# A gated graph network on one core: the first batch's preparation is rebuilt

## The chip, the cores and the metric

One Trainium2 chip, one of its cores. The metric is the device time of one execution in microseconds. One execution was profiled: its span runs from its first to its last instruction, and its own device time is given beside it.

## The reference

The input `x` is (128, 128, 128): 128 graphs of 128 nodes with 128 features. `adj` is (128, 128, 128) of integers. Cut to what matters:

```python
def _gru_cell(inp, h, w_ih, w_hh, b_ih, b_hh):
    gi = inp @ w_ih.T + b_ih
    gh = h @ w_hh.T + b_hh
    i_r, i_z, i_n = jnp.split(gi, 3, axis=-1)
    h_r, h_z, h_n = jnp.split(gh, 3, axis=-1)
    r = jax.nn.sigmoid(i_r + h_r)
    z = jax.nn.sigmoid(i_z + h_z)
    n = jnp.tanh(i_n + r * h_n)
    return (1.0 - z) * n + z * h

h = relu(layernorm(x))                 # over the features, no gain or bias
A = (adj != 0)
for i in range(3):                     # NUM_LAYERS
    m = einsum('bnd,de->bne', h, weight[i])
    aggr = einsum('bst,bsd->btd', A, m)
    h = _gru_cell(aggr, h, w_ih, w_hh, b_ih, b_hh)
return x + h
```

## The kernel before

**Tiles and steps.** Four graphs are one tile (128 partitions by 512 columns), four tiles one batch, and there are 8 batches. A batch takes 12 steps (3 layers by 4 tiles, the tile changing fastest), so there are 96 steps in all. `layer_tile(t)` gives layer and tile of a step. Each matrix of fp32 accuracy is held as two fp16 parts, hi and lo, so each `product` is three matmuls of 512 columns (L274 to L276).

**One step on TensorE** (`slot` of `pe`): the r product of the aggregate, the z product of the hidden state, the aggregation of the next step's tile (`aggregate`, eight matmuls of 128 columns, L287), the z product of the aggregate, the next step's r product of the hidden state (`hidden_r`), this step's n product of the aggregate, and the next step's n product of the hidden state (`hidden_n`). That is six products and one aggregation. `hidden_r` of layer 0 waits for `first_T_ready`, the landing of a transposed tile; the n product of the aggregate waits for `rgh_ready`.

**The other engines in a step.** ScalarE takes the sigmoid of r (L405), the hi part of the last step's new state (L413, `hT`), the hi part of the next aggregate (L389), the sigmoid of z (L420) and the tanh of n (L423). VectorE makes n_ps times (z - 1) (L552), the new state h (L559, which waits for GpSimd's `p_ready`), r times the hidden n product (L567, `rgh_ready`) and the lo part of the aggregate (L511). GpSimd makes the lo part of the new state (L669, `lo_ready`) and z times h (L685, `p_ready`). SyncE turns each new state into node-major form by a DMA transpose (L220), turns each normalised input tile (`turn_first`, L213), and issues all loads and stores. Each engine's instructions run in the order in which the program has them, so the order written out by hand decides who waits.

**Preparing a tile for layer 0.** VectorE: `bn_stats` (L475) and `bn_aggr` (L482). GpSimd: rstd by two small instructions (L646, L648). VectorE: shift (L488). ScalarE: four normalising activations into the PSUM tile `normed_ps` (L372), and the hi part (L379). VectorE: the lo part (L493). SyncE: the transpose into `hT`. GpSimd: `h32`, the sum of the two transposed parts (L652). The adjacency tile becomes fp16 on VectorE or GpSimd. In the loop all this is spread over the steps by tables (`STATS_AT`, `NORM_AT` and so on). For the first batch it stands ahead of step 0, tile after tile. ScalarE's and VectorE's waits on `first_lo_ready` and `first_hi_ready` let one tile at a time into `normed_ps`.

**Weights.** Each layer's `weight` is folded into `w_ih` by one fp32 matmul (`fold`, L336) into `fold_ps`, of two banks, and split into parts `wgi` (L438, L594). `w_hh` is split directly (L433, L594).

Of the kernel before, what the change touches and what calls it, by code (L numbers as in the profile page):

```python
# [14 lines left out]
LEAD = 8  # L15
EPS = 1e-5
# [3 lines left out]
W_AT, WIH_AT, WHH_AT, BIAS_AT = 0, LAYERS * P, (LAYERS + GATES) * P, (LAYERS + 2 * GATES) * P  # L20
PACKED = BIAS_AT + 2 * GATES
# [16 lines left out]

XT_LOAD_AT = (1, 2, 3, 4)
# [6 lines left out]
def due(at, kind, b, t, ahead=1):  # L46

    for j, slot in enumerate(at):
        if slot is not None and (t - slot) % STEPS == 0:
            new = b + ((t - slot) // STEPS + ahead)  # L50

            if kind == BODY or (ahead <= new and new < BATCHES):
                return new, j
    return None
# [18 lines left out]
def gnn_program(nc, x, x_t, adj, packed, out):  # L73
# [10 lines left out]
    with ExitStack() as ctx:  # L84
# [44 lines left out]
        normed_ps = psum("normed_ps", [TILE])  # L129
        fold_ps = psum("fold_ps", [2, TILE])  # L130
# [7 lines left out]
        whh_loaded, wih_loaded = sem("whh_loaded"), sem("wih_loaded")  # L138
# [20 lines left out]

        w_made, halves_made = sem("w_made"), sem("halves_made")  # L160
# [6 lines left out]
        def half_n(part):  # L167

            return (n_ps[:, (STEPS - 1) % 2, :] if part == 0 else normed_ps)[:, half(part)]
# [28 lines left out]
        def _(sp):  # L198
# [33 lines left out]
            def slot(kind, b, t):  # L232
# [9 lines left out]
                if live(kind, t - 1) and not last_layer(t - 1):  # L242
                    turn(b, t - 1)
# [3 lines left out]
            for j in (0, 1):  # L247
                load_x(0, j)
                load_adj(0, j)
            for j in (2, 3):  # L250
                load_x(0, j)
            for j in (2, 3):
                load_adj(0, j)
            for j in range(TILES):
                turn_first(0, j)
# [4 lines left out]
            with sp.Fori(0, batches - 2) as b:  # L260
                for t in range(LEAD, LEAD + STEPS):
                    slot(BODY, b, t)
# [7 lines left out]
        def _(pe):  # L270
# [39 lines left out]
            def slot(kind, b, t):  # L310
# [7 lines left out]
                if live(kind, t + 1):  # L318
                    aggregate(b, t + 1)
                if live(kind, t):  # L320
                    product(z_ps[:, :], wgi[:, l], agg, 1, first=False).then_inc(z_made, 1)
                if live(kind, t + 1):
                    hidden_r(b, t + 1)
# [5 lines left out]
                elif live(kind, t):  # L329
                    pe.wait_ge(rgh_ready, steps_to(b, t))  # L330
                    product(n_ps[:, t % 2, :], wgi[:, l], agg, 2, first=False, onto=True).then_inc(n_made, 1)
                if live(kind, t + 1):
                    hidden_n(kind, b, t + 1)

            def fold(l):
                nc.tensor.matmul(fold_ps[:, l % 2, 0:GATES * P], w_raw[:, W_AT + l * P:W_AT + (l + 1) * P],  # L336
                                 w_raw[:, WIH_AT:WIH_AT + GATES * P], start=True, stop=True).then_inc(w_folded, 1)
# [12 lines left out]
            for t in range(1, TILES - 1):  # L350
                slot(HEAD, 0, t)
            pe.wait_ge(wlo_ready, 3)
            slot(HEAD, 0, TILES - 1)
# [3 lines left out]
            for t in range(2 * TILES - 1, LEAD):  # L357
                slot(HEAD, 0, t)
            with pe.Fori(0, batches - 2) as b:
                for t in range(LEAD, LEAD + STEPS):  # L360
# [5 lines left out]
        def _(act):  # L366
            def norm(b, j, q):
                if q == 0:
                    act.wait_ge(shift_ready, tiles_to(b, j))
                    wait(act, first_lo_ready, tiles_to(b, j - 1))  # L370
                cols = slice(q * P, (q + 1) * P)
                done = nc.scalar.activation(normed_ps[:, cols], x_nat[:, j, cols], ACT.Relu,  # L372
                                            bias=shift[:, j, q:q + 1], scale=rstd[:, j, q:q + 1])
# [3 lines left out]
            def first_hi(b, j):  # L377
                act.wait_ge(normed_ready, tiles_to(b, j))
                nc.scalar.activation(nat[:, 0, j, 0, :], normed_ps[:, :], ACT.Copy).then_inc(first_hi_ready, 1)  # L379

            def norm_all(j):
                act.wait_ge(x_loaded[j], 16)
                for q in range(QUAD):
                    norm(0, j, q)
                first_hi(0, j)

            def agg_hi(b, t):
                act.wait_ge(agg_made, steps_to(b, t))
                nc.scalar.activation(aggT[:, t % 2, 0, :], agg_ps[:, :], ACT.Copy).then_inc(agg_hi_ready, 1)  # L389

# [11 lines left out]
            def slot(kind, b, t):  # L402
                if live(kind, t):
                    act.wait_ge(r_made, steps_to(b, t))
                    nc.scalar.activation(r_buf[:, t % 2, :], r_ps[:, :], ACT.Sigmoid,  # L405
                                         bias=bias_rz[:, 0:1], scale=1 / WSCALE).then_inc(r_ready, 1)
                for q in (1, 3):
                    if new := due(NORM_AT[q], kind, b, t):
                        norm(*new, q)
                if live(kind, t - 1) and not last_layer(t - 1):  # L410
                    l, j = layer_tile(t - 1)
                    act.wait_ge(h_ready, steps_to(b, t - 1))
                    nc.scalar.activation(hT[:, l + 1, j, 0, :], h32[:, l + 1, j, :], ACT.Copy).then_inc(hi_ready, 1)  # L413
# [4 lines left out]
                elif live(kind, t):  # L418
                    act.wait_ge(z_made, steps_to(b, t))
                    nc.scalar.activation(z_buf[:, t % 2, :], z_ps[:, :], ACT.Sigmoid,  # L420
                                         bias=bias_rz[:, 1:2], scale=1 / WSCALE).then_inc(z_ready, 1)
                    act.wait_ge(n_made, steps_to(b, t))
                    nc.scalar.activation(n_ps[:, t % 2, :], n_ps[:, t % 2, :], ACT.Tanh,  # L423
                                         bias=bias_in, scale=1 / WSCALE).then_inc(n_ready, 1)
                for q in (0, 2):
                    if new := due(NORM_AT[q], kind, b, t):
                        norm(*new, q)
# [30 lines left out]
            with act.Fori(0, batches - 2) as b:
                for t in range(LEAD, LEAD + STEPS):
# [9 lines left out]
        def _(dve):  # L469
            def half_moments(b, j, part):  # L470

                if part == 0:
                    dve.wait_ge(x_loaded[j], loads_to(b))
# [11 lines left out]
            def negated(b, j):  # L485
# [257 lines left out]
```

## Time and profile before

| what | value |
|---|---|
| median of 3 runs | 445.27 us (444.99 to 445.51) |
| the profiled execution's own time | 444.83 us |
| its span | 442.7 us |
| TensorE matmul busy | 424.3 us, 96% |
| VectorE, ScalarE, GpSimd busy | 77%, 78%, 75% |
| DMA engines' share on the main queue | 54.5% |

The first part of the page gives each engine's busy time; its strip of 40 slices shows TensorE at 9 or more tenths in all slices but the first three and the last. So the time outside the first 30 us and the last 6 us is steady, and a change to the first batch is read in the timeline of those first 30 us. The own time is 2.13 us above the span, and 0.44 us below the median.

### The profile page before, as it was taken

The page shows a single profiled execution, that of the slowest core. Times are in us where ns is not written, and L with a number is a line of the kernel's source. Part 1 is how long each engine was busy: PE and PEld are TensorE (multiplying, and loading weights), DVE is VectorE, ACT ScalarE, POOL GpSimd, SP SyncE. Part 2 cuts the span into 40 slices and gives each one's busy share as a digit, 9 for nine tenths or more (in the row PEclk, how much of TensorE's full clock was granted, in tenths as well). Part 3 has the DMA queues.
Part 4 walks back from the last instruction along what each step waited for, and adds up shares of the span by engine and source line. Part 5 has one row for each costly group of instructions (what it writes and reads, how often), then busy time and mean ns, then how long its engine had stood idle before and what let it go on. Part 6 is the DMA issues. An engine that isn't in the chain of part 4 may idle for free.

```text
span 442.7 us, 8311 instructions
## 1 busy us (share of the span) xinstructions
PE 424.3 (96%) x2508; PEld 213.7 (48%) x2508; DVE 341.8 (77%) x734; ACT 344.4 (78%) x616; POOL 333.0 (75%) x308
## 2 busy tenths in 40 slices
PE   3679999999999999999999999999999999999995
PEld 1234545455454545454554545454554545454542
DVE  4867788687878879787887879778887888776665
ACT  4768877888778887788878888788877888776764
POOL 2377688878798687978878787987789868787554
PEclk9999999999999999999999999999999999999999
DMA  6529843588427954288444865168642684334431
GB/s 243 123 44 216 190 101 93 123 190 186 99 90 170 218 113 118 71 194 210 94 118 96 208 170 118 71 146 234 141 118 72 170 209 95 96 91 105 92 71 71
DMA packets 120254, 59.51 MB, mean 134 GB/s; under 512 B 103472, under 2 KB 103856, under 8 KB 120240
## 3 DMA queue, kind: packets, MB, share of 16 engines
q1 hardware_dynamic: 119808, 58.61, 54.5%
q10 hardware_dynamic: 432, 0.72, 0.5%
q8 instruction: 7, 0.11, 0.1%
q14 instruction: 7, 0.06, 0.0%
HBM read 25.76 MB, written 8.39 MB: 77 GB/s over the span
## 4 chain that ended last, share of the span: by engine, by line
PE 92%; DVE 3%; POOL 2%; ACT 1%; DMA 1%; issue 1%; ACTq 0%; DVEq 0%; POOLq 0%
PE n_ps L274 9%; PE agg_ps L287 9%; PE n_ps L276 9%; PE n_ps L275 9%; PE r_ps L276 9%; PE r_ps L274 9%; PE r_ps L275 9%; PE z_ps L276 9%; PE z_ps L274 9%; PE z_ps L275 9%; POOL rstd L648 1%; POOL h L652 1%; DMA x_nat<-in_x 1%; ACT normed_ps L372 1%; DVE stats L475 1%
## 5 line engine op out<-in xcount | busy, mean ns | idle before, releaser
L685 POOL TENSOR_TENSOR p_buf<-z_buf,h 128x512 f32<-128x512 f32 x96 | 121.3, 1263 | 7.3 <-ACT z_buf L420 6.3
L669 POOL TENSOR_TENSOR hT<-h,hT 128x512 f16<-128x512 f32 x64 | 74.1, 1158 | 64.0 <-ACT hT L413 64.0
L552 DVE SCALAR_TENSOR_TENSOR n_ps<-z_buf,n_ps 128x512 f32<-128x512 f32 x95 | 66.1, 696 | 54.7 <-ACT n_ps L423 54.0
L423 ACT ACTIVATE n_ps<-n_ps,w_raw 128x512 f32<-128x512 f32 x95 | 62.9, 662 | 37.4 <-PE n_ps L276 37.4
L405 ACT ACTIVATE r_buf<-r_ps,bias_rz 128x512 f32<-128x512 f32 x96 | 66.0, 688 | 21.8 <-PE r_ps L276 17.4
L559 DVE TENSOR_TENSOR h<-p_buf,n_ps 128x512 f32<-128x512 f32 x94 | 64.6, 687 | 19.3 <-POOL p_buf L685 17.2
L511 DVE TENSOR_TENSOR aggT<-agg_ps,aggT 128x512 f16<-128x512 f32 x96 | 65.9, 687 | 14.2 <-ACT aggT L389 12.5
L567 DVE SCALAR_TENSOR_TENSOR n_ps<-n_ps,bias_hn,r_buf 128x512 f32<-128x512 f32 x95 | 71.5, 753 | 0.0
L420 ACT ACTIVATE z_buf<-z_ps,bias_rz 128x512 f32<-128x512 f32 x95 | 64.9, 683 | 1.5
L287 PEld LDWEIGHTS agg_ps<-adj,nat 128*128 128x128 f16 x768 | 51.2, 98 | 25.1 <-issue 2.8
L372 ACT ACTIVATE normed_ps<-x_nat,shift,rstd 128x128 f32<-128x128 f32 x128 | 57.6, 456 | 6.5 <-DVE shift L488 5.3
L389 ACT ACTIVATE aggT<-agg_ps 128x512 f16<-128x512 f32 x96 | 56.2, 586 | 7.2 <-PE agg_ps L287 6.5
L287 PE MATMUL agg_ps<-adj,nat 128*128 128x128 f16 x768 | 58.9, 220 | 1.4 <-DVE nat L493 1.4
L413 ACT ACTIVATE hT<-h 128x512 f16<-128x512 f32 x64 | 40.1, 626 | 16.1 <-DVE h L559 16.1
L676 POOL TENSOR_TENSOR x_out<-h,x_out 128x512 f32<-128x512 f32 x30 | 38.1, 1269 | 16.4 <-DVE h L559 16.4
L274 PE MATMUL r_ps<-hT,whh 128*128 128x512 f16 x96 | 36.6, 381 | 3.3 <-DMA hT<-nat 2.2
L274 PE MATMUL n_ps<-aggT,wgi 128*128 128x512 f16 x96 | 36.4, 379 | 2.9 <-DVE n_ps L567 2.9
L652 POOL TENSOR_TENSOR h<-hT 128x512 f32<-128x512 f16 x32 | 36.9, 1158 | 0.0
L274 PE MATMUL r_ps<-aggT,wgi 128*128 128x512 f16 x96 | 36.6, 382 | 0.0
L275 PE MATMUL r_ps<-aggT,wgi 128*128 128x512 f16 x96 | 36.6, 382 | 0.0
L276 PE MATMUL r_ps<-aggT,wgi 128*128 128x512 f16 x96 | 36.6, 382 | 0.0
L274 PE MATMUL z_ps<-hT,whh 128*128 128x512 f16 x96 | 36.6, 382 | 0.0
(83 smaller groups left out, 807.7 us busy)
## 6 DMA issues: line engine op xcount, KB each, us to landing
x_nat<-in_x SPq DMA_DIRECT2D x32, 256.0 KB, 2.9
adj_raw<-in_adj SPq DMA_DIRECT2D x32, 256.0 KB, 3.0
x_out<-in_x_t SPq DMA_DIRECT2D x32, 256.0 KB, 2.8
out<-x_out SPq DMA_DIRECT2D x31, 256.0 KB, 2.0
nat<-hT SPq DMA_TRANSPOSE x64, 3.1
hT<-nat SPq DMA_TRANSPOSE x32, 3.2
w_raw<-in_packed ACTq DMA_DIRECT2D x1, 384.0 KB, 4.7
w_raw<-in_packed ACTq DMA_DIRECT2D x1, 195.0 KB, 3.5
```

What stands on the lines that cost most here:

```text
L274: nc.tensor.matmul(ps, w[:, 0, cols], h[:, 0, :], start=first, stop=False, skip_group_check=onto)
L275: nc.tensor.matmul(ps, w[:, 0, cols], h[:, 1, :], start=False, stop=False, skip_group_check=onto)
L276: return nc.tensor.matmul(ps, w[:, 1, cols], h[:, 0, :], start=False, stop=last, skip_group_check=onto)
L287: last = nc.tensor.matmul(agg_ps[:, q * P:(q + 1) * P], nat[:, l, j, part, q * P:(q + 1) * P], adj16[:, j, q, :], start=(part == 0), stop= ...
L405: nc.scalar.activation(r_buf[:, t % 2, :], r_ps[:, :], ACT.Sigmoid, bias=bias_rz[:, 0:1], scale=1 / WSCALE).then_inc(r_ready, 1)
L420: nc.scalar.activation(z_buf[:, t % 2, :], z_ps[:, :], ACT.Sigmoid, bias=bias_rz[:, 1:2], scale=1 / WSCALE).then_inc(z_ready, 1)
L511: nc.vector.tensor_tensor(aggT[:, t % 2, 1, :], agg_ps[:, :], aggT[:, t % 2, 0, :], ALU.subtract).then_inc(agg_lo_ready, 1)
L552: nc.vector.scalar_tensor_tensor(n_ps[:, p, :], z_buf[:, p, :], 1.0, n_ps[:, p, :], ALU.subtract, ALU.mult).then_inc(q_ready, 1)
L559: nc.vector.tensor_tensor(target, p_buf[:, p, :], n_ps[:, p, :], ALU.subtract).then_inc(h_ready, 1)
L567: nc.vector.scalar_tensor_tensor(n_ps[:, t % 2, :], n_ps[:, t % 2, :], bias_hn[:, :], r_buf[:, t % 2, :], ALU.add, ALU.mult).then_inc(rgh_ ...
L669: nc.gpsimd.tensor_tensor(hT[:, l + 1, j, 1, :], h32[:, l + 1, j, :], hT[:, l + 1, j, 0, :], ALU.subtract).then_inc(lo_ready, 1)
L685: made = nc.gpsimd.tensor_tensor(p_buf[:, p, cols], z_buf[:, p, cols], h32[:, l, j, cols], ALU.mult)
```

## The change

The loads ahead of step 0 are ordered anew: the x of tiles 0 and 1 comes in halves, one half issued by SyncE and one by ScalarE, and the packed weights come in three pieces, layer 1's and 2's weights last. Tile 0 is made without `normed_ps`: VectorE subtracts the mean and takes the maximum with 0 in `x_nat`, ScalarE multiplies by rstd straight into the hi part, VectorE makes the lo part in four quarters. Tiles 1 to 3 go through a `normed_ps` of two banks (`fold_ps` keeps one). VectorE casts adjacency tiles 0 and 1, against a PSUM bank of zeros; GpSimd casts tiles 2 and 3. TensorE multiplies zeros: 6 matmuls ahead of the first fold and 22 behind it. In steps 0 to 2 the next step's `hidden_r` stands behind the n product (`late=True`). Folds 1 and 2 stand behind steps 0 and 3. The orders of steps 0 to 3 on ScalarE, VectorE, GpSimd and SyncE are written out by hand with the preparation of tiles 1 to 3 between their parts. The second batch's preparation has times of its own (`SECOND`), and 20 steps stand ahead of a loop of 5 turns, in place of 8 ahead of 6.

```diff
+FIRST = LEAD + STEPS
+WARM, WARM_FOLDED = 6, 22
+SECOND = {
+    STATS_AT: (2, 3, 5, 7), MOMENTS_AT: (3, 4, 6, 8), SHIFT_AT: (4, 5, 7, 9),
+    NORM_AT[0]: (4, 5, 7, 9), NORM_AT[1]: (5, 6, 8, 10), NORM_AT[3]: (6, 7, 9, 11),
+    FIRST_HI_AT: (6, 7, 9, 11), FIRST_LO_AT: (7, 8, 10, 12), H32_AT: (9, 10, 11, 14),
+}
...
 # SyncE
-            for j in (0, 1):
-                load_x(0, j)
-                load_adj(0, j)
...
-            for t in range(LEAD):
+            for j in range(2):
+                sp.dma_start(x_nat[:, j, 0:TILE // 2], x_dram[0, j][:, 0:TILE // 2]).then_inc(head_x[j][0], 16)
+            sp.dma_start(w_raw[:, 0:WHH_AT], packed[:, 0:WHH_AT]).then_inc(wih_loaded, 16)
+            load_adj(0, 0)
+            load_adj(0, 2)
+            load_x(0, 3)
+            load_adj(0, 1)
+            load_adj(0, 3)
+            sp.dma_start(w_raw[:, W_NEXT_AT:PACKED], packed[:, W_NEXT_AT:PACKED]).then_inc(next_loaded, 16)
+            for j in range(TILES - 1):
+                sp.wait_ge(head_lo, parts_to(j))
+                turn_into_hT(j)
                 if j < 2:
                     load_x(1, j)
+            slot(HEAD, 0, 0)
+            slot(HEAD, 0, 1)
+            slot(HEAD, 0, 2, turned=False)
+            sp.wait_ge(head_lo, parts_to(TILES - 1))
+            turn_into_hT(TILES - 1)
+            turn(0, 1)
+            for t in range(3, FIRST):
                 slot(HEAD, 0, t)
 # TensorE
+                if live(kind, t + 1) and late:
+                    hidden_r(b, t + 1)
                 if live(kind, t + 1):
                     hidden_n(kind, b, t + 1)
...
+            def keep_warm(n):
+                for _ in range(n):
+                    nc.tensor.matmul(r_ps[:, :], aggT[:, 1, 1, 0:P], aggT[:, 1, 1, :], start=True, stop=True)
+
+            pe.wait_ge(warm_made, 1)
+            keep_warm(WARM)
             pe.wait_ge(wih_loaded, 16)
             fold(0)
-            fold(1)
-            aggregate(0, 0)
-            pe.wait_ge(wlo_ready, 1)
+            keep_warm(WARM_FOLDED)
+            aggregate(HEAD, 0, 0)
+            pe.wait_ge(wlo_ready, 2)
             hidden_r(0, 0)
             hidden_n(HEAD, 0, 0)
-            pe.wait_ge(wlo_ready, 2)
-            slot(HEAD, 0, 0)
+            slot(HEAD, 0, 0, late=True)
+            pe.wait_ge(next_loaded, 16)
+            fold(1)
+            for t in range(1, TILES - 1):
+                slot(HEAD, 0, t, late=True)
+            slot(HEAD, 0, TILES - 1)
             pe.wait_ge(wlo_ready, 3)
             fold(2)
-            for t in range(1, TILES - 1):
-                slot(HEAD, 0, t)
...
 # ScalarE
+            for j in range(2):
+                act.dma_start(x_nat[:, j, TILE // 2:TILE], x_dram[0, j][:, TILE // 2:TILE]).then_inc(head_x[j][1], 16)
+            act.dma_start(w_raw[:, WHH_AT:W_NEXT_AT], packed[:, WHH_AT:W_NEXT_AT]).then_inc(whh_loaded, 16)
+            act.dma_start(x_nat[:, 2, :], x_dram[0, 2]).then_inc(x_loaded[2], 16)
...
             whh_hi()
-            norm_all(0)
+            head_first_tile()
             wgi_hi(0)
-            norm_all(1)
+            for q in range(QUAD):
+                head_norm(1, q)
+            head_first_hi(1)
+            agg_hi(0, 0)
+            for q in range(QUAD - 1):
+                head_norm(2, q)
+            act.wait_ge(bias_ready, 2)
+            r_sigmoid(0, 0)
+            head_norm(2, QUAD - 1)
+            head_first_hi(2)
+            agg_hi(0, 1)
+            z_sigmoid(0, 0)
+            tanh(0, 0)
+            r_sigmoid(0, 1)
+            head_norm(3, 0)
+            agg_hi(0, 2)
+            head_norm(3, 1)
+            z_sigmoid(0, 1)
+            head_norm(3, 2)
+            head_norm(3, 3)
+            head_first_hi(3)
+            tanh(0, 1)
+            state_hi(0, 0)
+            slot(HEAD, 0, 2)
             wgi_hi(1)
...
 # VectorE
+            nc.vector.memset(aggT[:, 1, 1, :], 0.0).then_inc(warm_made, 1)
+            nc.vector.memset(n_ps[:, 1, :], 0.0).then_inc(head_zero, 1)
+            head_stats(0)
+            head_moments(0)
+            head_relu()
+            split_lo(0, whh, w_raw[:, WHH_AT:WHH_AT + GATES * P])
+            head_stats(1)
+            head_moments(1)
+            for q in range(QUAD):
+                head_first_tile_lo(q)
...
+            shifted(0, 1).then_inc(head_shift, 1)
+            head_stats(2)
+            head_moments(2)
+            head_cast(0)
+            split_wgi(0)
+            head_first_lo(1)
+            shifted(0, 2).then_inc(head_shift, 1)
             agg_lo(0, 0)
+            head_cast(1)
+            head_stats(3)
             dve.wait_ge(bias_ready, 2)
+            reset(0, 0)
+            head_moments(3)
+            head_first_lo(2)
+            agg_lo(0, 1)
+            shifted(0, 3).then_inc(head_shift, 1)
+            new_state(HEAD, 0, 0)
+            reset(0, 1)
+            agg_lo(0, 2)
+            head_first_lo(3)
+            slot(HEAD, 0, 2)
+            split_wgi(1)
...
 # GpSimd
+            inverse_std(0, 0)
+            inverse_std(0, 1)
+            head_cast(2)
+            inverse_std(0, 2)
+            head_cast(3)
+            first_h32(0, 0)
+            inverse_std(0, 3)
+            times_state(HEAD, 0, 0)
+            first_h32(0, 1)
+            state_lo(0, 0)
+            times_state(HEAD, 0, 1)
+            first_h32(0, 2)
+            state_lo(0, 1)
+            times_state(HEAD, 0, 2)
+            first_h32(0, 3)
```

The new helpers do what their names say: `reset` is the instruction of L567, `new_state` those of L552 and L559, `state_hi` L413, `state_lo` L669, `times_state` L685, `turn_into_hT` the transpose of L213.

## Rows read from the trace of the kernel before

**Rows 1.** Windows: stretch, its length, busy us of each engine (instructions), granted clock, DMA.

```profile
13.46:17.68 4.22, 4.22 (x11) 1.43 (x12) 3.89 (x16) 2.21 (x6) 1.35 (x2) 1.00 0.69 168
26.77:29.48 2.71, 0.01 (x2) 0.01 (x1) 1.42 (x3) 0.70 (x2) 1.19 (x1) 1.00 0.00 0
29.48:436.66 407.18, 407.15 (x2436) 206.28 (x2436) 320.81 (x660) 325.73 (x577) 319.06 (x285) 1.00 0.56 134
```

**Rows 2.** Waits of TensorE: who waited for whom, us in total, times, longest.

```profile
PE n_ps L274 <- DVE n_ps L567: 2.9, 2, 2.7
```

**Rows 3.** Timeline, 4 to 7 us: start, us, what [idle before, releaser].

```profile
4.06 0.87 DVE L475 BATCH_NORM_STATS2 stats<-x_nat 128x6 f32<-128x128 f32 x4 [4.06 <-DMA x_nat<-in_x]
4.24 0.52 ACT L433 ACTIVATE whh<-w_raw 128x384 f16<-128x384 f32 x1 [1.08 <-DMA w_raw<-in_packed]
4.97 0.38 DVE L482 BATCH_NORM_AGGREGATE mean_var<-stats 128x2 f32<-128x6 f32 x4
...
5.78 1.04 POOL L648 TENSOR_TENSOR rstd<-var_eps,minus_half 128x4 f32<-128x4 f32 x1
```

**Rows 4.** Timeline of TensorE, 5 to 18 us.

```profile
5.90 2.93 PE L336 MATMUL fold_ps<-w_raw 128*128 128x384 f32 x4 [5.90 <-DMA w_raw<-in_packed]
...
17.25 0.63 PE L274 MATMUL z_ps<-hT,whh 128*128 128x512 f16 x1
17.68 0.56 PE L275 MATMUL z_ps<-hT,whh 128*128 128x512 f16 x1
```

**Rows 5.** Timeline of TensorE, 22 to 34 us: a fold and a steady step.

```profile
22.93 0.81 PE L336 MATMUL fold_ps<-w_raw 128*128 128x384 f32 x2
...
32.08 0.61 PE L287 MATMUL agg_ps<-adj,nat 128*128 128x128 f16 x8
...
33.17 0.38 PE L274 MATMUL r_ps<-hT,whh 128*128 128x512 f16 x1
...
33.82 0.38 PE L274 MATMUL n_ps<-aggT,wgi 128*128 128x512 f16 x1
```

**Rows 6.** The page's costliest groups: busy us, mean ns | idle before.

```profile
L685 POOL TENSOR_TENSOR p_buf<-z_buf,h 128x512 f32<-128x512 f32 x96 | 121.3, 1263 | 7.3 <-ACT z_buf L420 6.3
L669 POOL TENSOR_TENSOR hT<-h,hT 128x512 f16<-128x512 f32 x64 | 74.1, 1158 | 64.0 <-ACT hT L413 64.0
...
L511 DVE TENSOR_TENSOR aggT<-agg_ps,aggT 128x512 f16<-128x512 f32 x96 | 65.9, 687 | 14.2 <-ACT aggT L389 12.5
L567 DVE SCALAR_TENSOR_TENSOR n_ps<-n_ps,bias_hn,r_buf 128x512 f32<-128x512 f32 x95 | 71.5, 753 | 0.0
```

**Rows 7.** Timeline of ScalarE, one step.

```profile
31.63 0.69 ACT L405 ACTIVATE r_buf<-r_ps,bias_rz 128x512 f32<-128x512 f32 x1 [0.22 <-PE r_ps L276]
32.22 0.46 ACT L372 ACTIVATE normed_ps<-x_nat,shift,rstd 128x128 f32<-128x128 f32 x1
32.70 0.63 ACT L413 ACTIVATE hT<-h 128x512 f16<-128x512 f32 x1
33.23 0.58 ACT L389 ACTIVATE aggT<-agg_ps 128x512 f16<-128x512 f32 x1
```

**Rows 8.** Timeline of SyncE's DMA issues, 30 to 33 us.

```profile
30.73 1.23 SPq L220 DMA_TRANSPOSE nat<-hT  x1
32.02 0.57 SPq L205 DMA_DIRECT2D x_out<-in_x_t  x1
32.64 0.43 SPq L200 DMA_DIRECT2D x_nat<-in_x  x1
```

**Rows 9.** The page's DMA issues: median us from issue to landing.

```profile
hT<-nat SPq DMA_TRANSPOSE x32, 3.2
```

**Rows 10.** DMA issues, the one transpose issued at 38.13: us to landing.

```profile
hT<-nat SPq DMA_TRANSPOSE x1, 4.0
```

**Rows 11.** Windows behind the last matmul, as in the first group.

```profile
438.40:440.70 2.30, 0.00 (x0) 0.00 (x0) 1.60 (x5) 0.43 (x1) 0.60 (x1) 1.00 0.31 114
440.70:442.70 2.00, 0.00 (x0) 0.00 (x0) 0.00 (x0) 0.00 (x0) 0.00 (x0) 0.65 0.29 98
```

More of the change, by code:

```diff
@@ L46, in due @@
 def due(at, kind, b, t, ahead=1):
+    if kind == HEAD and t in SECOND.get(at, ()):
+        return 1, SECOND[at].index(t)
     for j, slot in enumerate(at):
@@ L50, in due @@
             new = b + ((t - slot) // STEPS + ahead)
-            if kind == BODY or (ahead <= new and new < BATCHES):
+            if kind == BODY or (new >= (2 if kind == HEAD and at in SECOND else ahead) and new < BATCHES):
                 return new, j
@@ L167, in half_n @@
         def half_n(part):
-            return (n_ps[:, (STEPS - 1) % 2, :] if part == 0 else normed_ps)[:, half(part)]
+            return (n_ps[:, (STEPS - 1) % 2, :] if part == 0 else normed_ps[:, 0, :])[:, half(part)]
         def steps_to(b, t):
@@ L318, in slot @@
                 if live(kind, t + 1):
-                    aggregate(b, t + 1)
+                    aggregate(kind, b, t + 1)
                 if live(kind, t):
                     product(z_ps[:, :], wgi[:, l], agg, 1, first=False).then_inc(z_made, 1)
-                if live(kind, t + 1):
+                if live(kind, t + 1) and not late:
                     hidden_r(b, t + 1)
@@ L366, in _, with normed, norm @@
         def _(act):
-            def norm(b, j, q):
-                if q == 0:
[L369 to L373, printed above, removed]
+            def normed(j, q):
+                cols = slice(q * P, (q + 1) * P)
+                return nc.scalar.activation(normed_ps[:, j % 2, cols], x_nat[:, j, cols], ACT.Relu,
+                                            bias=shift[:, j, q:q + 1], scale=rstd[:, j, q:q + 1])
+            def norm(kind, b, j, q):
+                if q == 0:
+                    act.wait_ge(shift_ready, made_to(b, j))
+                    if kind == HEAD and b == 1 and j < 2:
+                        act.wait_ge(head_lo, parts_to(TILES - 2 + j))
+                    else:
+                        act.wait_ge(first_lo_ready, made_to(b, j - 2))
+                done = normed(j, q)
                 if q + 1 == QUAD:
@@ L418, in slot @@
                 elif live(kind, t):
[L419 to L424, printed above, removed]
+                    z_sigmoid(b, t)
+                    tanh(b, t)
                 for q in (0, 2):
                     if new := due(NORM_AT[q], kind, b, t):
-                        norm(*new, q)
+                        norm(kind, *new, q)
                 if new := due(FIRST_HI_AT, kind, b, t):
@@ L631, in _ @@
-            dve.wait_ge(bias_ready, 2)
-            slot(HEAD, 0, 0)
-            split_lo(3, wgi[:, 2], fold_ps[:, 0, 0:GATES * P])
-            for t in range(1, LEAD):
-                slot(HEAD, 0, t)
-            with dve.Fori(0, batches - 2) as b:
-                for t in range(LEAD, LEAD + STEPS):
+            shifted(0, 1).then_inc(head_shift, 1)
[5 more added lines that the diff above has]
+            shifted(0, 2).then_inc(head_shift, 1)
@@ L638, in _ @@
+            slot(HEAD, 0, TILES + 1)
+            split_wgi(2)
+            dve.wait_ge(wlo_ready, 1 + LAYERS)
+            nc.vector.memset(fold_ps[:, :], 0.0).then_inc(zero_made, 1)
+            for t in range(TILES + 2, FIRST):
+                slot(HEAD, 0, t)
+            with dve.Fori(0, batches - 3) as b:
+                for t in range(FIRST, FIRST + STEPS):
                     slot(BODY, b, t)
```

319 lines of the change are left out of this document (177 added, 142 removed).

## The prediction, made before the result was known

> **What bounds the kernel now.** I read the windows by stage first. From 29.48 to 436.66 TensorE is busy 407.15 of 407.18 us [rows 1]: every other engine has slack and the end moves exactly with the moment at which the unbroken stream of matmuls begins. The change leaves that stream's work as it is, so I look for the last wait ahead of it. The waits of TensorE name it: 2.7 us for VectorE's L567, ending at 29.48 [rows 2]. Behind it the order is fixed, and I measure the new kernel at one fixed place in the stream, the start of `hidden_r` of step 3, at 33.17 before [rows 5].
>
> At that place the work still to do is equal in both: before, n of step 2 (0.65 us, 33.17 to 33.82 [rows 5]) still follows and fold 2 is done; after, n of step 2 is done (`late`) and fold 2 follows (0.64: 0.81 less the 0.17 by which a matmul's time overlaps the next [rows 5]). The two cancel. So new span = 442.70 + (new start of `hidden_r` 3, less 33.17), if nothing breaks the stream later.
>
> **Part 1: until the first aggregation, W.** Tile 0's x lands at 4.06 now [rows 3]; as halves on two queues with nothing ahead I take 3.4 (estimate; between 2.4 and 4.06). It doesn't decide: VectorE makes the statistics of tile 1 only after the split of `whh`, and `whh` now has two loads ahead of it on ScalarE. It landed in time for 4.24 [rows 3]; each issue takes about 0.43 (as the last in [rows 8]), so about 5.1. Then 0.52 (hi), 0.55 (lo), 0.9 (statistics; four took 0.87 to 0.91), and mean and variance start at 7.05. rstd ends 1.85 after such a start (4.97 to 5.78 + 1.04 [rows 3]): 8.9. Shift 0.16, statistics and moments of tile 2 1.2, and the cast of adjacency 0, now against PSUM, 0.68 as L511 is [rows 6]: adjacency 0 is ready at 11.0. Tile 0's own parts are ready well ahead, about 8.1 (they ended at 10.1), and its transpose is issued at 8.1 and needed at W + 0.45: hidden.
>
> TensorE comes later, because it must first do the zeros. Fold 0 waits for a smaller load, third on SyncE: 5.2 (now 5.90 [rows 4]; estimate, between 4.5 and 5.9). One fold took half of 2.93, so 1.45 [rows 4]: 6.65. Then 22 matmuls of 512 columns. They cost 0.43 us each at the 1.2 GHz level (17.25 to 17.68 [rows 4]) and 0.216 at 2.4 GHz (a third of the 0.65 of a product [rows 5]). Before, TensorE worked without a break for 4.22 us until the spacing halved [rows 1, 4]. With 5.2 as the start the same comes at 9.4: 6.4 matmuls at 0.43 (2.75 us), 15.6 at 0.216 (3.4 us). W = 12.8. Ends: all fast 11.4, all slow 16.1. So the zeros cost 1.8 us over adjacency's 11.0 and buy the fast level for what follows.
>
> **Part 2: W to the sigmoid of r of step 1, R.** Aggregation 0.65 with its signal, hi part 0.6, lo part 0.69 [rows 6, 7], signals 0.16: r of step 0 starts at W + 2.1. Then without a wait: r, z, z (3 x 0.65), aggregation 0.45, n, `hidden_r` 1, `hidden_n` 1 (3 x 0.65), fold 1 0.64: 5.0. `reset` of step 0 just makes it (sigmoid from W + 2.95, 0.69, then 0.75). In steady state the sigmoid starts 0.85 behind its product's first matmul (32.08 less two products is 30.78; sigmoid at 31.63 [rows 5, 7]). R = W + 2.1 + 5.0 + 0.85 = W + 7.95 = 20.7. Fold 1, done in idle time before, is now 0.64 on this path; it is in the 5.0.
>
> **Part 3: R to `hidden_r` of step 3.** This is where I think the order hurts. ScalarE's order behind R is: sigmoid r, one norm, aggregate hi, norm, sigmoid z, two norms, `head_first_hi(3)`, tanh, `state_hi(0, 0)`. Instructions of a row overlap by 0.1 (31.63 to 32.22 for 0.69 [rows 7]), so: 0.59, 0.39, a wait until the aggregation is done (R + 1.1), 0.48, 0.39, 0.59, 0.39, 0.49, 0.56, 0.56, 0.63: `state_hi` ends at R + 5.2. GpSimd's `state_lo(0, 0)` takes 1.16 [rows 6]: R + 6.45. SyncE waits for it in `slot(HEAD, 0, 1)`, and behind that wait are queued: turn 0's transpose (issue 1.29 to the next), two loads of transposed x and one of the second batch's x (0.6, 0.45, 0.6 [rows 8]), and only then `turn_into_hT(3)`: issued at R + 9.5. A transpose lands 3.2 us after its issue in the median, and one with loads just ahead of it 4.0 [rows 9, 10]; I take 3.5. `hidden_r` 3 starts at R + 13.05.
>
> VectorE's `reset(2)` comes sooner: `times_state` 1 behind `state_lo` (1.26 [rows 6]), h 0.69, reset 0.75: n of step 2 at R + 9.25. TensorE runs out of work at R + 5.9 (nine products and aggregations behind r of step 1), idles 3.35, does n for 0.65, and idles 3.15 more. The result: `hidden_r` 3 at 20.7 + 13.05 = 33.75 against 33.17, +0.6.
>
> **Part 4: the clock in these two gaps.** Before, one gap of 2.71 us passed at full clock [rows 1]. After the last matmul (ends 438.3) the clock was granted in full to 440.7 and then fell: 0.65 on average over the last 2 us [rows 11]. The new gaps are 6.5 us idle in 7.15. So I expect TensorE to fall to 1.2 GHz and the stream to begin slowly. Its price: as long a slow stretch as the one before, 4.22 us, of which half is lost, 2.1. Ends: nothing, and 4.1 (from 5.90 to 17.68 TensorE was slow for 8.2 busy us [rows 1, 4], half of it lost).
>
> The Trainium skill, "TensorE: Matmul & The Clock Gate", section "HAM oscillation — how this bites in real kernels", says that waits for a DMA between bursts of matmuls throttle the array again, and that a slow stretch costs its length times one half. By that rule the sum is +0.6 + 2.1; by the 2.71 us gap alone it would be +0.6. The trace shows both a gap survived and a fall, as said.
>
> **Costed at nothing.** The casts on GpSimd (1.93 each in the loop) delay tile 2's rstd by 0.5, hidden behind the zeros; if W were 11.0 it would still only meet ScalarE's wait for the aggregation. The second bank of `normed_ps` and the shorter loop touch nothing that TensorE waits for. The second batch's new times put VectorE's lo part and statistics into one step (0.69 + 0.48 ahead of `agg_lo`): the steady step leaves about that (lo part of the aggregate ends 0.8 before its matmul even with a lo part ahead); if the cover goes, 0.3. The four loads that SyncE issues ahead of turn 3 are counted above.
>
> **Sum.** 442.70 + 0.6 + 2.1 = 445.4; with the 2.13 outside the span 447.5; the profiled execution lies 0.44 below the median, so 448.0.
>
> **The rivals.**
> - *The clock survives the gaps* (as over the 2.71 us): +0.6, 445.9. Chance 0.17. It decides that one product stands between the gaps.
> - *The clock is high already at fold 0 and survives*: W = 11.4, R = 19.3, -0.8, 444.5; with the transpose landing in 3.2, 444.2. For it: six zeros precede. Against it: 3 us of folds and an aggregation before did not suffice to make the matmuls at 13.46 fast. Chance 0.08.
> - *Tile 3's transpose isn't late*, the other side: then n of step 2 is the last wait, at R + 9.25, and `hidden_r` follows at R + 9.9 = 30.6, -2.6, 442.7; with W = 11.4, 441.3. It needs SyncE to reach `turn_into_hT(3)` before R + 6.8, so 2.7 us earlier than summed: turn 0's input would have to be ready before `head_first_hi(3)`. Chance 0.18, for an error of mine in the order.
> - *The zeros run slowly to the end*: W = 16.1, +3.9 with or without a later fall, 449.2 to 451.3. Chance 0.07.
> - The likeliest: gaps, and the clock falls. 448.0, its own range 446.4 to 449.8 (W 11.4 to 13.9, landing 3.2 to 4.0, price 1.5 to 3.4). Chance 0.5.
>
> **The numbers.** 0.2% is 0.9 us here, about what a measurement of this kernel can tell from no change. Slower by more: the likeliest 0.49, the slow zeros 0.07, a little of the first rival: 0.59. Within: most of the first rival and half of the second: 0.18. Faster: the third and the rest: 0.23. The range goes from 442.6 (the third rival's first figure) to 449.8; W beyond either end and the fastest form of the third rival are left out.
>
> **What the new profile would show.** Zeros spaced 0.43 then 0.216 from about 9.4, and the first aggregation at 12.8. The sigmoid of r of step 1 near 20.7. SyncE's transpose of tile 3 behind three loads, some 2.9 us behind turn 0's. Two waits of TensorE, about 3.3 us for VectorE's reset and 3.1 us for the transpose, and matmuls at 0.43 after them. I am wrong if tile 3's transpose is issued while TensorE still has work, if TensorE's idle time in steps 1 and 2 is below 4 us, or if the products behind it are spaced 0.216 from the first.

## The result

The changed kernel takes 451.91 us (median of 4 runs, 451.12 to 453.54) against 445.13 us: it is slower, ratio 1.0158 with a 95% interval of 1.0133 to 1.0183. The profiled execution took 451.24 us with a span of 449.5 us, 6.8 us more than before. The forecast was slower, 448.0 us, so 2.7 us; the size was missed by 4 us, and the time lies above the range's end of 449.8. The kernel before ran 59 more times beside the experiments below, 24 times in 444.8 to 445.3 us and 35 times in 446.3 to 447.0, for a reason that no kept trace shows; the four runs here lie with the quicker ones, so against the later median of 446.5 us the change costs some 5.5 us.

The waits of TensorE in the changed kernel (who waited for whom, us in total, times, longest):

```profile
PE n_ps L317 <- DVE n_ps L678: 5.4, 3, 2.9
PE r_ps L317 <- DMA hT<-nat: 5.1, 1, 5.1
PE fold_ps L386 <- DMA w_raw<-in_packed: 2.5, 1, 2.5
PE r_ps L392 <- DVE aggT L747: 1.2, 1, 1.2
PE agg_ps L333 <- DVE adj L615: 0.7, 1, 0.7
```

The first row answers to [rows 2]: three waits in place of two for VectorE's reset (L678, was L567). The second is the wait for the transpose of tile 3, in a place where TensorE had none before. Its timeline on TensorE:

```profile
29.90 0.39 PE L317 MATMUL n_ps<-aggT,wgi 128*128 128x512 f16 x1 [2.94 <-DVE n_ps L678]
...
35.84 0.61 PE L317 MATMUL r_ps<-hT,whh 128*128 128x512 f16 x1 [5.12 <-DMA hT<-nat]
36.24 0.63 PE L318 MATMUL r_ps<-hT,whh 128*128 128x512 f16 x1
...
38.77 0.38 PE L318 MATMUL r_ps<-aggT,wgi 128*128 128x512 f16 x1
...
55.01 0.38 PE L319 MATMUL r_ps<-hT,whh 128*128 128x512 f16 x1
56.83 0.39 PE L317 MATMUL n_ps<-aggT,wgi 128*128 128x512 f16 x1 [1.43 <-DVE n_ps L678]
...
88.75 0.39 PE L317 MATMUL n_ps<-aggT,wgi 128*128 128x512 f16 x1 [1.03 <-DVE n_ps L678]
```

And the windows (stretch, length, busy of PE, PEld, DVE, ACT, POOL, granted clock, DMA share, GB/s), which answer to [rows 1]:

```profile
26.80:29.90 3.10, 0.16 (x1) 0.00 (x1) 1.41 (x3) 0.69 (x2) 2.69 (x3) 1.00 0.51 91
30.70:35.84 5.14, 0.03 (x1) 0.00 (x1) 2.59 (x6) 1.16 (x3) 1.59 (x2) 0.62 1.20 212
35.84:38.77 2.93, 2.93 (x8) 1.04 (x9) 0.00 (x0) 0.00 (x0) 1.15 (x1) 0.51 0.35 111
56.83:443.40 386.57, 385.54 (x2306) 195.06 (x2306) 305.06 (x627) 308.34 (x548) 305.48 (x273) 1.00 0.55 131
```

The clock is read here from the spacing of the matmuls first, 0.43 us at 1.2 GHz and 0.216 at 2.4, and from the granted clock second, because the two don't always agree: in the kernel before it is given as 1.00 from 13.46 to 17.68, where the matmuls are spaced 0.43 [rows 1, 4].

The whole 6.8 us can be read from these rows. `hidden_r` of step 3 starts at 35.84 in place of 33.17 [rows 5]: 2.7. The seven matmuls up to 38.77 take 2.93 in place of 7 x 0.216 = 1.5, at a granted clock of 0.51: 1.4. The matmul due at 55.23 starts at 56.83: 1.6. The one at 88.75 waited 1.0 plus the 0.2 that the row's modelled end hides: 1.2. Sum 6.9. From 56.83 on TensorE is idle for 1.03 us, which is this last wait, so nothing else breaks the stream.

### The profile page after: what moved, and what is told of

Read it like the earlier page. It is cut to its first block, busy times and chain, and to the rows that moved or that the text cites. A ratio compares the mean times of both kernels' runs of the same rounds, so it can differ in the third digit from the quotient of the medians.

```text
span 449.5 us, 8235 instructions
## 1 busy us (share of the span) xinstructions
PE 429.7 (96%) x2536; PEld 215.1 (48%) x2536; DVE 344.0 (77%) x740; ACT 342.0 (76%) x615; POOL 336.2 (75%) x310
## 4 chain that ended last, share of the span: by engine, by line
PE 88%; POOL 3%; DVE 3%; DMA 2%; issue 2%; ACT 1%; SPq 1%; ACTq 0%; POOLq 0%; DVEq 0%
PE agg_ps L333 9%; PE n_ps L317 9%; PE r_ps L317 9%; PE r_ps L319 9%; PE r_ps L318 9%; PE n_ps L319 9%; PE n_ps L318 9%; PE z_ps L319 9%; PE z_ps L317 9%; PE z_ps L318 9%; DMA hT<-nat 1%; DMA w_raw<-in_packed 1%; POOL p_buf L847 1%; POOL h L808 0%; POOL rstd L804 0%
## 5 line engine op out<-in xcount | busy, mean ns | idle before, releaser
L678 DVE SCALAR_TENSOR_TENSOR n_ps<-n_ps,bias_hn,r_buf 128x512 f32<-128x512 f32 x95 | 71.6, 753 | 7.5 <-ACT r_buf L471 7.5
L426 ACT ACTIVATE normed_ps<-x_nat,shift,rstd 128x128 f32<-128x128 f32 x124 | 56.1, 457 | 4.8 <-DVE shift L600 4.0
L317 PE MATMUL r_ps<-hT,whh 128*128 128x512 f16 x96 | 36.6, 381 | 5.1 <-DMA hT<-nat 5.1
L319 PE MATMUL r_ps<-hT,whh 128*128 128x512 f16 x96 | 36.6, 382 | 0.0
L318 PE MATMUL r_ps<-hT,whh 128*128 128x512 f16 x96 | 36.6, 382 | 0.0
L317 PE MATMUL r_ps<-aggT,wgi 128*128 128x512 f16 x96 | 36.6, 381 | 0.0
L318 PE MATMUL n_ps<-hT,whh 128*128 128x512 f16 x96 | 36.5, 381 | 0.0
```

The source lines that it names most:

```text
L317: nc.tensor.matmul(ps, w[:, 0, cols], h[:, 0, :], start=first, stop=False, skip_group_check=onto)
L318: nc.tensor.matmul(ps, w[:, 0, cols], h[:, 1, :], start=False, stop=False, skip_group_check=onto)
L319: return nc.tensor.matmul(ps, w[:, 1, cols], h[:, 0, :], start=False, stop=last, skip_group_check=onto)
L678: nc.vector.scalar_tensor_tensor(n_ps[:, t % 2, :], n_ps[:, t % 2, :], bias_hn[:, :], r_buf[:, t % 2, :], ALU.add, ALU.mult).then_inc(rgh_ ...
```

## The experiments

Each kernel is timed beside the kernel before on the same chip: the first four on one chip, the next four on a second, the last four on a third. The kernel before has medians of 446.4 to 446.5 there, but its runs spread from 444.8 to 447.0 us, so differences under some 1.5 us between experiments are read in the traces and not in the medians. For the same reason a ratio can differ by up to 0.002 from that of the two medians.

**Once more, unaltered.**

> The changed kernel once more, unaltered, for the spread of its waits. My reading of its first profile: TensorE idle 3.3 us before n of step 2, idle 5.1 us until tile 3's transpose lands (5.7 us behind its issue), about 2.9 us of matmuls at half speed, and two later waits of 1.6 and 1.2 us; some 6.8 us slower than the kernel before. If the long landing or the slow stretch was chance, the transpose lands in under 4.5 us here and the time is 2 us lower; if they belong to the order, all five figures come again within 0.5 us.

452.04 us, ratio 1.0135 (1.0103 to 1.0168). Waits of 2.9, 4.5, 1.4 and 1.0 us; the transpose again landed 5.7 us behind its issue. So the long landing belongs to the order. Two of the five figures did not come again within 0.5 us: the wait of 5.1 is 4.5, and the slow stretch of 2.9 is 3.8. What differed is when the clock fell, here already in the first wait. n of step 2 itself ran slowly, and so did all behind it until 40.0; in the stretch before it the granted clock was 0.91:

```profile
27.00:30.29 3.29, 0.35 (x3) 0.01 (x1) 1.42 (x3) 0.70 (x2) 2.88 (x3) 0.91 0.44 86
30.29:36.23 5.94, 1.46 (x4) 0.28 (x4) 3.25 (x8) 2.06 (x4) 2.37 (x2) 0.50 1.14 210
36.23:40.00 3.77, 3.77 (x10) 1.33 (x10) 0.00 (x0) 0.00 (x0) 1.15 (x1) 0.51 0.27 86
```

**Tile 3's transpose first.**

```diff
             slot(HEAD, 0, 0)
-            slot(HEAD, 0, 1)
-            slot(HEAD, 0, 2, turned=False)
             sp.wait_ge(head_lo, parts_to(TILES - 1))
             turn_into_hT(TILES - 1)
+            slot(HEAD, 0, 1)
+            slot(HEAD, 0, 2, turned=False)
             turn(0, 1)
```

> SyncE turns tile 3 before step 0's new state and before the three loads. Theory (the transpose stands behind work that TensorE does not need): it is issued near 25.6 and lands near 28.8, TensorE's last long wait is n of step 2 at 29.9, hidden_r of step 3 starts at 30.6 in place of 35.8, no slow matmuls follow: 5.2 + 1.4 = 6.6 us less than the changed kernel, about 445.2 us. Rival (the clock falls in the 3.3 us gap alone): the transpose is early, yet matmuls behind n of step 2 are spaced 0.43: some 5 us less, 446.8. Rival (the transpose was not the wait): less than 1 us.

447.57 us, ratio 1.0026 (1.0009 to 1.0044): 4.5 us less than the changed kernel on the same chip, and not the theory's 6.6. TensorE no longer waits for the transpose at all. Its last long wait is n of step 2, and behind that the clock is down, as the first rival said:

```profile
31.69 0.61 PE L317 MATMUL n_ps<-aggT,wgi 128*128 128x512 f16 x1 [2.94 <-DVE n_ps L678]
32.10 0.63 PE L318 MATMUL n_ps<-aggT,wgi 128*128 128x512 f16 x1
```

The row's 31.69 in place of 29.90 is a later start of everything in that execution (its first weights landed 5.8 us behind their issue, not 4.8).

**The loads behind it.**

```diff
             slot(HEAD, 0, 0)
-            slot(HEAD, 0, 1)
-            slot(HEAD, 0, 2, turned=False)
+            turn(0, 0)
             sp.wait_ge(head_lo, parts_to(TILES - 1))
             turn_into_hT(TILES - 1)
+            slot(HEAD, 0, 1, turned=False)
+            slot(HEAD, 0, 2, turned=False)
             turn(0, 1)
```

> SyncE keeps turn 0's transpose first, but issues the three loads behind tile 3's transpose. Theory (its data stood in line behind three loads of 256 KB): issued at 28.6, landing in 3.1 to 4.5 us because only the other transpose is ahead, hidden_r of step 3 at 32 to 33; the idle time falls to about 5 us: 3 to 4 us less than the changed kernel, about 448. Rival (the long landing is a stall of the DMA engines of its own, as their traffic in one microsecond almost ceased): landing still 5 us or more, 1.5 us less.

448.19 us, ratio 1.0064 (1.0042 to 1.0085). With another transpose just ahead but no loads it lands in 3.2 us, and TensorE waits 0.4 us for it. The rows of the DMA issues, of the changed kernel (issued at 30.13) and then of this one (issued at 28.34):

```profile
hT<-nat SPq DMA_TRANSPOSE x1, 5.7
```

```profile
hT<-nat SPq DMA_TRANSPOSE x1, 3.2
```

So the 2.5 us are the place behind three loads of 256 KB, and not a stall of its own. The time, 3.9 us less than the changed kernel's, is as the theory said. Whether the loads delay it because they are on the same queue, or would from any queue, was not tried.

**The split of layer 2's weight, later.**

```diff
             slot(HEAD, 0, TILES + 1)
+            slot(HEAD, 0, TILES + 2)
             split_wgi(2)
             dve.wait_ge(wlo_ready, 1 + LAYERS)
             nc.vector.memset(fold_ps[:, :], 0.0).then_inc(zero_made, 1)
-            for t in range(TILES + 2, FIRST):
+            for t in range(TILES + 3, FIRST):
```

> VectorE splits layer 2's folded weight behind step 6's instructions and not ahead of step 5's new state. Theory: the 1.6 us wait of TensorE near 55 us goes, the rest stays: 1.6 us less, 450.3. Rival (the wait there is GpSimd's or ScalarE's and only moves): less than 0.5 us.

453.65 us, ratio 1.0151 (1.0093 to 1.0209), too wide to show 1.6 us: its runs went from 449.84 to 454.34, and in the profiled one the zeros ran slowly for longer, so that aggregation 0 came at 14.46 and not at 12.80. The trace does show what the edit did: the wait of 1.43 is gone, and a wait of 0.47 for the split itself comes a step later. 1.0 us is won and not 1.6. What held VectorE in the changed kernel is this, on VectorE and then on ScalarE:

```profile
53.60 0.56 DVE L741 SCALAR_TENSOR_TENSOR wgi<-fold_ps,wgi 128x384 f16<-128x384 f32 x1 [1.64 <-ACT wgi L528]
54.34 0.48 DVE L789 MEMSET fold_ps<- 128x512 f32 x1 [0.18 <-DVE wgi L741]
54.74 0.64 DVE L666 SCALAR_TENSOR_TENSOR n_ps<-z_buf,n_ps 128x512 f32<-128x512 f32 x1
```

```profile
51.74 0.66 ACT L481 ACTIVATE n_ps<-n_ps,w_raw 128x512 f32<-128x512 f32 x1 [0.39 <-PE n_ps L319]
52.33 0.83 ACT L426 ACTIVATE normed_ps<-x_nat,shift,rstd 128x128 f32<-128x128 f32 x2
53.10 0.47 ACT L528 ACTIVATE wgi<-fold_ps 128x384 f16<-128x384 f32 x1
```

The tanh of step 5 was there at 52.4, but VectorE's next instruction in order was the split, whose hi part stood behind two norms of the second batch; the new state began at 54.74.

**Four moves together.** Tile 3's transpose first; the hi and lo parts of layer 2's weight behind step 4, the zeros behind step 6; h32 of the second batch's tile 2 in step 12.

```diff
-    FIRST_HI_AT: (6, 7, 9, 11), FIRST_LO_AT: (7, 8, 10, 12), H32_AT: (9, 10, 11, 14),
+    FIRST_HI_AT: (6, 7, 9, 11), FIRST_LO_AT: (7, 8, 10, 12), H32_AT: (9, 10, 12, 14),
...
 # ScalarE
-            for t in range(TILES - 1, TILES + 2):
+            for t in range(TILES - 1, TILES + 1):
                 slot(HEAD, 0, t)
             wgi_hi(2)
-            for t in range(TILES + 2, FIRST):
+            for t in range(TILES + 1, FIRST):
                 slot(HEAD, 0, t)
...
 # VectorE
-            slot(HEAD, 0, TILES + 1)
             split_wgi(2)
+            slot(HEAD, 0, TILES + 1)
+            slot(HEAD, 0, TILES + 2)
             dve.wait_ge(wlo_ready, 1 + LAYERS)
...
```

> The changed kernel with four moves: tile 3's transpose first (as before in this study), layer 2's split on ScalarE and VectorE one step earlier and its zeros one step later, and the second batch's h32 of tile 2 one step later. Theory (the excess is four separate waits): the waits near 55 us and 87 us go (1.6 + 1.2 us) on top of the transpose; what is left is the 2.9 us wait for n of step 2 and the slow matmuls behind it; some 2.8 us less than with the transpose alone, 444.8, level with the kernel before. Rival (GpSimd has too much to do in steps 11 to 13 wherever h32 stands): the wait near 87 us only moves, 446.

446.76 us, ratio 1.0019 (1.0001 to 1.0037), 0.8 us less than with the transpose alone (on another chip) and not 2.8. The waits of 1.43 and 1.03 are both gone, but each has a successor at a neighbouring step: 0.44 at n of step 5, where the split now stands, in place of 1.43 at n of step 6, and 0.84 at n of step 14 in place of 1.03 at n of step 13. So 1.2 us is won in the trace, nearly all of it at the split, and for GpSimd the rival is right, its wait only moves:

```profile
46.80 0.39 PE L317 MATMUL n_ps<-aggT,wgi 128*128 128x512 f16 x1 [0.44 <-DVE n_ps L678]
...
87.29 0.39 PE L317 MATMUL n_ps<-aggT,wgi 128*128 128x512 f16 x1 [0.84 <-DVE n_ps L678]
```

In the changed kernel GpSimd works without a break from 80.4 to 89: h32 of the second batch's tile 2 and the rstd of the third batch, both in step 11, stand ahead of the adjacency casts of steps 12 and 13. VectorE's new state of step 12 waits 1.87 us for GpSimd's product. The rows are of GpSimd and then of VectorE:

```profile
80.44 1.15 POOL L808 TENSOR_TENSOR h<-hT 128x512 f32<-128x512 f16 x1
81.56 0.19 POOL L802 TENSOR_TENSOR var_eps<-mean_var,eps 128x4 f32<-128x4 f32 x1
81.83 1.02 POOL L804 TENSOR_TENSOR rstd<-var_eps,minus_half 128x4 f32<-128x4 f32 x1
82.83 1.93 POOL L816 TENSOR_SCALAR adj<-adj_raw 128x512 f16<-128x512 int32 x1
84.74 1.27 POOL L836 TENSOR_TENSOR x_out<-h,x_out 128x512 f32<-128x512 f32 x1
85.96 1.27 POOL L847 TENSOR_TENSOR p_buf<-z_buf,h 128x512 f32<-128x512 f32 x1
```

```profile
87.34 0.69 DVE L673 TENSOR_TENSOR h<-p_buf,n_ps 128x512 f32<-128x512 f32 x1 [1.87 <-POOL p_buf L847]
```

**And ScalarE's order.**

```diff
             agg_hi(0, 2)
-            head_norm(3, 1)
+            state_hi(0, 0)
             z_sigmoid(0, 1)
+            head_norm(3, 1)
             head_norm(3, 2)
+            tanh(0, 1)
             head_norm(3, 3)
             head_first_hi(3)
-            tanh(0, 1)
-            state_hi(0, 0)
             slot(HEAD, 0, 2)
```

> As the kernel of four moves, and ScalarE makes the hi part of step 0's new state right behind the aggregate of step 2, ahead of three norms, and tanh of step 1 ahead of the last norm. Theory (n of step 2 waits for ScalarE's late hi part, through GpSimd's lo part and product): hi part 2.8 us sooner, the 2.9 us wait of TensorE falls below 1 us, the clock stays up: 2.5 to 4 us less than the kernel of four moves, about 441.5. Rival (tile 3's lo part, then 0.5 us later, takes its place): 1.5 us less.

444.91 us, ratio 0.9983 (0.9967 to 0.9999), 1.9 us less than with the four moves, nearer to the rival's 1.5. The wait for n of step 2 fell from 2.9 to 0.65, but 1.0 for tile 3's lo part and 1.5 for its transpose took its place. The profiled execution is the slowest of its runs, 448.75 us: aggregation 0 came only at 16.01, behind slow zeros. And the clock did not stay up: behind the wait of 1.46 the matmuls are spaced 0.43.

```profile
34.18 0.61 PE L317 MATMUL r_ps<-hT,whh 128*128 128x512 f16 x1 [1.46 <-DMA hT<-nat]
34.58 0.63 PE L318 MATMUL r_ps<-hT,whh 128*128 128x512 f16 x1
```

**w_hh first.**

```diff
+            act.dma_start(w_raw[:, WHH_AT:W_NEXT_AT], packed[:, WHH_AT:W_NEXT_AT]).then_inc(whh_loaded, 16)
             for j in range(2):
                 act.dma_start(x_nat[:, j, TILE // 2:TILE], x_dram[0, j][:, TILE // 2:TILE]).then_inc(head_x[j][1], 16)
-            act.dma_start(w_raw[:, WHH_AT:W_NEXT_AT], packed[:, WHH_AT:W_NEXT_AT]).then_inc(whh_loaded, 16)
```

> As the kernel with ScalarE's new order, and ScalarE loads w_hh ahead of its halves of x. Theory (adjacency and aggregation 0 come at 12.8 because w_hh, third in its queue, lands at 6.7 and tile 1's statistics stand behind its split): w_hh lands 1 to 2 us sooner, adjacency 0 is ready 1 us sooner, but the 22 zeros then end last, at 12.1 to 13: 0 to 0.7 us less. Rival (x in halves is what matters): tile 0's x lands 0.8 us later and the time rises by as much.

444.48 us, ratio 0.9965 (0.9943 to 0.9988); 0.4 us less, inside the spread. w_hh landed 3.0 us behind its issue and adjacency 0 was ready at 11.85, but the aggregation waited for the zeros until 14.67.

**No zeros.**

```diff
-WARM, WARM_FOLDED = 6, 22
+WARM, WARM_FOLDED = 0, 0
```

> The changed kernel without the 28 matmuls of zeros. Theory (they raise the clock and cost nothing, as adjacency 0 comes later than their end): aggregation 0 starts as before at 12.8, the products behind it are spaced 0.43 for some 4 us: 2 us more until r of step 1, n of step 2 2 us later, and in all 1.5 to 2.5 us more than the changed kernel. Rival (TensorE waits for others there anyway): within 0.7 us.

454.28 us, ratio 1.0181 (1.0152 to 1.0211), 2.2 us more than the changed kernel run again (on another chip). TensorE waits 4.6 us for adjacency 0 and then starts slowly. In this one profile the aggregation came 1.5 us later, at 14.34, because w_hh landed 6.5 us behind its issue and not 5.0; that is not the zeros' doing. The slow matmuls up to 17.72 cost another 1.5, and that is what the zeros save.

**12 zeros.**

```diff
-WARM, WARM_FOLDED = 6, 22
+WARM, WARM_FOLDED = 6, 12
```

> As the kernel that loads w_hh first, with 12 zeros behind the first fold in place of 22. Seen there: the fold waited until 6.85, the zeros ran to 14.7 at two speeds, and adjacency 0 had been ready at 11.85. Theory (the zeros are the last wait ahead of aggregation 0): it starts 2 to 2.8 us sooner and the time falls by 1 to 2.5 us, to about 442.5, unless the clock rises late. Rival (the clock then rises only behind the aggregation, and the matmuls of 0.43 take back what was won): within 0.7 us of 22 zeros.

The line is one edit more on the kernel that loads w_hh first. 442.30 us, ratio 0.9914 (0.9893 to 0.9935): 0.9% faster than the kernel before, and the best of all. Each of its six runs is below the quickest of the kernel before on that chip, 444.9. It is 2.2 us less than with 22 zeros (on another chip), and in the trace aggregation 0 starts as much sooner, at 12.45. No stretch behind it is slow:

```profile
12.45:26.20 13.75, 12.84 (x75) 6.08 (x73) 9.55 (x21) 10.57 (x21) 10.23 (x10) 1.00 0.27 63
26.20:30.00 3.80, 2.51 (x16) 1.10 (x17) 3.52 (x9) 2.35 (x5) 1.69 (x3) 1.00 0.67 128
```

**12 zeros, and the first weights second in SyncE's queue.**

```diff
             for j in range(2):
                 sp.dma_start(x_nat[:, j, 0:TILE // 2], x_dram[0, j][:, 0:TILE // 2]).then_inc(head_x[j][0], 16)
+                if j == 0:
+                    sp.dma_start(w_raw[:, 0:WHH_AT], packed[:, 0:WHH_AT]).then_inc(wih_loaded, 16)
-            sp.dma_start(w_raw[:, 0:WHH_AT], packed[:, 0:WHH_AT]).then_inc(wih_loaded, 16)
```

> As the kernel of 12 zeros, and SyncE issues the first weights second, ahead of tile 1's half. Theory (what the first fold waits for is its load, whose landing was 3.8 to 6.3 us behind its issue over the runs): the fold starts 0.5 us sooner, the time falls by 0.3 to 0.5 us. Rival (fold and zeros no longer bind at 12): no difference over 0.3 us.

442.46 us, ratio 0.9918 (0.9898 to 0.9939): no gain, as the rival said. In its profiled execution, the slowest of its runs at 444.86 us, the fold started 1.6 us sooner, the zeros ended at 8.16, TensorE waited 4.0 us for adjacency 0, and in that wait the clock fell again, just before the aggregation:

```profile
5.41:8.16 2.75, 2.75 (x13) 1.08 (x11) 2.68 (x16) 0.70 (x3) 1.38 (x2) 1.00 0.93 342
8.16:12.13 3.97, 0.00 (x1) 0.01 (x1) 3.67 (x20) 2.70 (x8) 3.58 (x5) 0.85 0.86 239
12.13:18.00 5.87, 5.87 (x22) 2.71 (x23) 3.47 (x10) 3.06 (x7) 3.81 (x3) 0.52 0.52 131
```

**`late` undone in the changed kernel.**

```diff
-            slot(HEAD, 0, 0, late=True)
+            slot(HEAD, 0, 0)
...
-                slot(HEAD, 0, t, late=True)
+                slot(HEAD, 0, t)
```

> The changed kernel with hidden_r ahead of the n product again in steps 0 to 2, as before the change. Theory (tile 3's transpose is the last wait): n of step 2 now waits behind it, so n and all that hangs on it come 5 to 6 us later, but TensorE's order needs only 0.65 us more at that place; h of step 2 and the steps behind it come late too and add up to 1 us of waits: 0.6 to 1.7 us more than the changed kernel, 453. Rival (n of step 2 isn't needed before): within 0.5 us.

452.80 us, ratio 1.0153 (1.0122 to 1.0184). One wait of 7.6 us for the transpose, which landed in 4.4, takes the place of two. The difference to the changed kernel, 0.8, is inside the spread; theory and rival aren't told apart.

**12 zeros in the changed kernel.**

```diff
-WARM, WARM_FOLDED = 6, 22
+WARM, WARM_FOLDED = 6, 12
```

> The changed kernel with 12 zeros behind the fold in place of 22, nothing else. Theory (w_hh third in the queue makes adjacency 0 late, so the zeros bind in some runs only): aggregation 0 between 12 and 13.5, 0.3 to 1.5 us less than the changed kernel. Rival (zeros never bind): no difference; or, if the clock rises late, up to 1 us more.

452.20 us, ratio 1.0137 (1.0106 to 1.0168): no difference. In its trace aggregation 0 came at 12.47, 0.3 us sooner, and waited for adjacency, but behind the transpose twelve matmuls ran slowly and not seven, which cost 1.0 us more. Whether fewer zeros made that stretch longer isn't shown: the unaltered kernel has ten in its second profile. So in the changed kernel no gain from fewer zeros is shown; in the mended one it is.

## Why the prediction was right or wrong

- **The place and the direction: right.** The last wait ahead of the stream is `hidden_r` of step 3 for tile 3's transpose, behind turn 0's and three loads. SyncE issued it at 30.13; the forecast's R + 9.5 gave 30.2. Putting it first took away 4.5 us.
- **W, predicted 12.8: 12.80, by luck.** The predicted path was the zeros', from a fold at 5.2. The fold came at 6.48, but the clock had risen before it, so the zeros ended at 12.1. Adjacency 0, forecast for 11.0, came last (0.67 us of wait), because w_hh landed at 6.7 and not at 5.1. So the errors cancelled. In the second profile the clock rose during the zeros and they ended last, as forecast: W was 13.19. Over the other profiles with 22 zeros it lay between 12.61 and 16.01.
- **R, predicted 20.7: 20.83**, and n of step 2, predicted 29.95, started at 29.90. These are ScalarE's order:

```profile
20.83 0.69 ACT L471 ACTIVATE r_buf<-r_ps,bias_rz 128x512 f32<-128x512 f32 x1 [1.78 <-PE r_ps L319]
...
24.24 0.60 ACT L463 ACTIVATE nat<-normed_ps 128x512 f16<-128x512 f32 x1
24.73 0.66 ACT L481 ACTIVATE n_ps<-n_ps,w_raw 128x512 f32<-128x512 f32 x1
25.30 0.63 ACT L487 ACTIVATE hT<-h 128x512 f16<-128x512 f32 x1
```

  The hi part ends at 25.93, R + 5.1; forecast R + 5.2.
- **The landing: mis-sized.** "I take 3.5" measured 5.7 (5.7 to 5.9 in five profiles with this order, 4.4 in the one with `late` undone); it is +2.2 of the miss, and the first step that failed. The step took the landing of one transpose behind two spread-out loads [rows 10]. Here turn 0's transpose and three loads were issued in the 2.9 us before it, on one queue. Without the loads it measured 3.2.
- **The clock: right that it falls, and the price was fair.** 2.1 predicted, 1.4 measured in the first profile: seven slow matmuls and not ten. In four more profiles with this transpose late and 12, 22 or no zeros, the slow stretch behind it cost 1.5 to 2.4. A gap of 2.71 us before left the granted clock at 1.00 [rows 1] in the one profile; waits of 2.94 us left it up in four profiles of the changed kernels and brought it down in four. What decides between the two no run shows.
- **"Costed at nothing": wrong, and the largest term, 2.8 us.** The sentence on the second batch's new times looked at VectorE's lo part and statistics alone, and TensorE has no wait for those. What cost was beside them: the split of layer 2's weight ahead of step 5's new state (1.6), because ScalarE's norms stand ahead of the split's hi part; and GpSimd's h32, rstd and casts of steps 11 to 13 in one stretch (1.2). The first is shown by moving the split, which won 1.0. The second is read from the trace: moving h32 by a step only moved the wait, and no run removed it.
- So +0.6 + 2.1 became 2.7 + 1.4 + 2.8. The rival "tile 3's transpose isn't late" is refuted by the waits, "the clock survives" by the spacing of 0.43. Of the second rival, the clock was high at fold 0 in the first profile, but adjacency kept W from 11.4, and the clock fell later.
- The range's end of 449.8 is less than its three terms give when all lie at their upper ends (W 13.9, landing 4.0, price 3.4): 450.9. The measured 451.91 lies above that too, by the waits that were put at nothing.

## What to carry to other kernels

An engine's hand-written order is a queue for every later instruction: for each waiting one, ask what stands behind it, and give the thing that the busiest engine needs next its place by when it is ready, not by its number. Price a DMA's landing with what is issued just ahead of it: here the same transpose took 3.2 us behind another transpose, and 5.7 with three loads of 256 KB between them. Work added beside a steady stage must be summed for each engine over each step, and work that only keeps the clock up must end when the real work is ready: with `w_hh` loaded first 22 zeros held the aggregation up until 14.67, though adjacency 0 was ready at 11.85, and 12 that ended 4.0 us too soon let the clock fall.

## What the runs showed that I had not expected

The load of the first weights (256 KB, third on SyncE's queue) landed between 3.8 and 6.3 us behind its issue from one kernel's profile to the next with the same order of loads on that queue, and the first fold moved along. The changed kernel's start hangs on two loads of weights, on this one through the fold and on w_hh, issued at the same time by ScalarE, through adjacency 0. The 28 matmuls of zeros save 1.5 us in the trace of the changed kernel (2.2 between the medians), while in the mended one 10 of them fewer are worth 2.2. And the clock can fall in a short wait: with ScalarE's new order it fell in one of 1.46 us that came behind waits of 1.03 and 0.65, while in the next kernel's profile it stayed up over waits of 1.03, 0.65 and 1.80 us.
